# Output bias by a dot product on VectorE and ScalarE instead of sixteen small matmuls, and z of tiles 0 and 1 scaled ahead of x

### What does this kernel compute?

```python
inv = rsqrt(bn_var + 1e-5)
h = (x - bn_mean) * (bn_gamma * inv) + bn_beta       # x: 8 x 256 x 80 x 80
X = rfft2(h, norm='ortho')
h = irfft2(X * (alpha_real + 1j * alpha_imag), s=(H, W), norm='ortho')
res2 = h
t = conv1x1(h, pi_w, pi_b)
y = gelu(dwconv3(t, dw_w, dw_b))                     # depthwise, 3 x 3
y = conv1x1(y, fpw_w, fpw_b)
y = gelu(conv1x1(y, ffn1_w, ffn1_b))                 # 256 to 512 channels
y = conv1x1(y, ffn2_w, ffn2_b)                       # 512 to 256
h = conv1x1(y, po_w, po_b) + res2
out = conv1x1(h, post_w, post_b) + x
```

### What was edited?

ffn2_b is spread to a row over all partitions by two matmuls with an identity that GpSimd makes, and copied by ScalarE. VectorE multiplies po by this row, ScalarE sums each row of the product and adds po_b; the result, in a high and a low part, is laid in two spare columns behind tile 0 of the inputs of the post stage, so that post of it comes out in a spare column of out_ps. ScalarE adds post_b when it takes tile 0. For tiles 0 and 1, ScalarE now scales z out of PSUM and adds the shift, and VectorE then adds the scaled x. In VectorE's order, split_g1(2) comes one tap earlier and split_g2(2, 1) ahead of res_low(6).

The diff, without the declarations of semaphores:

```diff
@@ -48,8 +48,10 @@
 CONV_STEPS = KC * len(TAPS)
 PASSES = [(0, 0), (1, 0), (0, 1)]
 FIRST_LATE = 7
+Z_FIRST = 2
 RES_PARTS = [KC] * 2 + [1] * (TILES - 2)
 ADD_BY_DMA = TILES - 2
+BIAS_COLUMNS = 2
 EPS = 1e-5
 BN_STEPS = 4 + KC + 1 + 2 * 3 + 4
 
@@ -139,7 +141,10 @@
         late_rows = [t1_sb[:, k, 1 + TILE_AT[FIRST_LATE]:, :].rearrange("p r w -> p (r w)") for k in range(KC)]
         raw2 = late_rows[0][:, 0:raw_w2.shape[1]]
         r_post, r_po, r_ffn2 = views(raw2, [(KC, C), (KC, C), (KC, E2)])
-        r_p, r_pi = views(late_rows[1][:, 0:2 * KC * C], [(KC, C), (KC, C)])
+        r_p, r_pi, po_ffn2 = views(late_rows[1][:, 0:3 * KC * C], [(KC, C), (KC, C), (KC, C)])
+        ffn2_b_all = late_rows[1][:, 3 * KC * C:3 * KC * C + C]
+        ident = late_rows[1][:, 3 * KC * C + C:3 * KC * C + C + 128]
+        po_dot = sb("po_dot", [128, KC])
         acc_sb = sb("acc_sb", [128, 2, KC, PAIR_PX])
         g1_h = sb("g1_h", [128, KC, NPX], f32r)
         g1_l = sb("g1_l", [128, KC, NPX], f32r)
@@ -162,7 +167,7 @@
         z_ps, t1_ps, f1_ps = banks("z_ps"), banks("t1_ps"), banks("f1_ps")
         out_ps2 = ctx.enter_context(nc.psum_tensor("out_ps", [128, 2, BANK], f32))
         out_ps = [out_ps2[:, c, :] for c in range(2)]
-        b_out_ps = out_ps[0][:, 0:2 * KC]
+        b_out_ps = [ps[:, npx(0):npx(0) + 1] for ps in out_ps]
 
         def b1_part(q):
             return t1_ps[1][:, q * 2 * KE:(q + 1) * 2 * KE]
...
@@ -343,7 +351,10 @@
                 wait_slot(pe, xw_loaded, t)
                 rows = TILE_ROWS[t] // GROUPS
                 for c in range(first, stop):
-                    wait_for(pe, res2_done, t - 1, KC, 1 + c)
+                    if t - 1 < Z_FIRST:
+                        wait_for(pe, affine_done, t - 1, KC, 1 + c)
+                    else:
+                        wait_for(pe, res2_done, t - 1, KC, 1 + c)
                     z = z_ps[c][:, 0:npx(t)].rearrange("p (e n) -> p e n", e=2)
                     for g in range(GROUPS):
                         for e in range(2):
@@ -378,6 +389,7 @@
                 if t == 0 and first == 0:
                     pe.wait_ge(b1_taken, 2)
                     pe.wait_ge(p_copied, 1)
+                    pe.wait_ge(row_spread, 1)
                 wait_for(pe, g1_h_done, t, 1, 1)
                 wait_for(pe, g1_l_done, t, 1, 1)
                 for c in range(first, last):
@@ -396,25 +408,16 @@
                 if t == 0:
                     pe.wait_ge(post_split, 2)
                     pe.wait_ge(w2_split, 2)
-                    pe.wait_ge(b_out_taken, 1)
+                    pe.wait_ge(bias_h_done, KC)
+                    pe.wait_ge(bias_l_done, KC)
+                columns = npx(t) + (BIAS_COLUMNS if t == 0 else 0)
                 for c in range(KC):
                     if t - 1 < ADD_BY_DMA:
                         wait_for(pe, out_taken, t - 1, KC, 1 + c)
                     else:
                         pe.wait_ge(out_added, KC * (t - 1 - ADD_BY_DMA) + 1 + c)
-                    mov = [[m[:, t % RES_SLOTS, k, 0:npx(t)] for m in (res_h, res_l)] for k in range(KC)]
-                    products(out_ps[c][:, 0:npx(t)], [chunk(post_hl, k, c) for k in range(KC)], mov, True, False)
-
-
-            def make_b_out():
-                pe.wait_ge(p_copied, 1)
-                pe.wait_ge(w2_split, 1)
-                for o in range(KC):
-                    for i, (w, b) in enumerate(((r_p, "ffn2_b"), (r_post, "po_b"))):
-                        for q in range(KC):
-                            last = mm(b_out_ps[:, 2 * o:2 * o + 1], w[:, q, o * 128:(o + 1) * 128], v(b, q),
-                                      start=(i == 0 and q == 0), stop=(i == 1 and q == KC - 1))
-                last.then_inc(b_out_made, 1)
+                    mov = [[m[:, t % RES_SLOTS, k, 0:columns] for m in (res_h, res_l)] for k in range(KC)]
+                    products(out_ps[c][:, 0:columns], [chunk(post_hl, k, c) for k in range(KC)], mov, True, False)
 
             def w2_stage(t):
@@ -447,6 +450,16 @@
                               start=True, stop=True)
                 last.then_inc(b1_made, 1)
 
+
+
+            def make_row():
+                pe.wait_ge(ident_set, 2)
+                pe.wait_ge(vecs_loaded, 16)
+                pe.wait_ge(t1_taken, KC)
+                for q in range(KC):
+                    last = mm(f1_ps[0][:, q * 128:(q + 1) * 128], v("ffn2_b", q).to_broadcast([128, 128]), ident,
+                              start=True, stop=True)
+                last.then_inc(row_made, 1)
 
             def make_p(k):
                 pe.wait_ge(raw2_loaded, 16)
@@ -489,11 +502,11 @@
             z_stage(2, 1, 2)
             make_w2(0)
             make_w2(1)
+            make_row()
             z_stage(3, 0, 1)
             w1_stage(0, 0, 3)
             z_stage(3, 1, 2)
             w1_stage(0, 3, KE)
-            make_b_out()
             t1_stage(2)
             z_stage(4)
             t1_stage(3)
@@ -530,11 +543,19 @@
                 activation(bn[:, unused, :], bn[:, var, :], ACT.Gelu)
 
-            def affine(t):
-                if not exists(t):
-                    return
+
+            def affine_z(t):
                 if t == 0:
                     act.wait_ge(bn_step, BN_STEPS)
+                for k in range(KC):
+                    wait_for(act, z_done, t, KC, 1 + k)
+                    activation(xres_sb[:, t, k, 0:npx(t)].rearrange("p (n e) -> p n e", e=2),
+                               z_ps[k][:, 0:npx(t)].rearrange("p (e n) -> p n e", e=2), ACT.Identity,
+                               bias=bn_col(shift_x, k), scale=bn_col(gain_z, k)).then_inc(affine_done, 1)
+
+            def affine(t):
+                if not exists(t):
+                    return
                 wait_slot(act, x_loaded, t)
                 for k in range(KC):
                     a = x_sb[:, t % X_SLOTS, k, 0:npx(t)]
@@ -601,11 +622,13 @@
             def take_out(t):
                 if not 0 <= t < ADD_BY_DMA:
                     return
-                if t == 0:
-                    act.wait_ge(b_out_taken, 1)
                 wait_slot(act, out_stored, t - 2)
                 for k in range(KC):
                     wait_for(act, out_ready, t, KC, 1 + k)
+                    if t == 0:
+                        activation(b_out[:, k:k + 1], b_out_ps[k], ACT.Identity, bias=v("post_b", k)) \
+                            .then_inc(b_out_taken, 1)
+                        act.wait_ge(b_out_taken, k + 1)
                     activation(xres_sb[:, t % 2, k, 0:npx(t)], out_ps[k][:, 0:npx(t)], ACT.Identity,
                                bias=b_out[:, k:k + 1]).then_inc(out_taken, 1)
 
@@ -620,6 +643,22 @@
             def copy_p():
                 act.wait_ge(p_made, 2)
                 activation(r_p[:, :, :].rearrange("p k n -> p (k n)"), p_ps, ACT.Copy).then_inc(p_copied, 1)
+
+
+            def bias_dot():
+                act.wait_ge(po_multiplied, 1)
+                for q in range(KC):
+                    activation(po_ffn2[:, q, :], po_ffn2[:, q, :], ACT.Identity, accum_out=po_dot[:, q:q + 1]) \
+                        .then_inc(po_dotted, 1)
+                for q in range(KC):
+                    act.wait_ge(po_dotted, q + 1)
+                    activation(res_h[:, 0, q, npx(0):npx(0) + BIAS_COLUMNS],
+                               po_dot[:, q:q + 1].to_broadcast([128, BIAS_COLUMNS]), ACT.Identity,
+                               bias=v("po_b", q)).then_inc(bias_h_done, 1)
+
+            def spread_row():
+                act.wait_ge(row_made, 1)
+                activation(ffn2_b_all, f1_ps[0][:, 0:C], ACT.Copy).then_inc(row_spread, 1)
 
             def copy_post():
                 act.wait_ge(raw2_loaded, 16)
@@ -641,9 +680,9 @@
             copy_w1(0)
             copy_w1(1)
             copy_pi()
-            affine(0)
+            affine_z(0)
             res_high(0)
-            affine(1)
+            affine_z(1)
             res_high(1)
             take_t1(0)
             take_t1(1)
@@ -651,6 +690,7 @@
             affine(2)
             copy_post()
             gelu1(0)
+            spread_row()
             copy_w2(0)
             res_high(2)
             copy_w2(1)
@@ -658,6 +698,7 @@
             affine(3)
             affine(4)
             gelu2(0, 1)
+            bias_dot()
             res_high(3)
             take_t1(2)
             take_t1(3)
@@ -754,6 +795,12 @@
                     return
                 for k in range(KC):
                     wait_for(dve, affine_done, t, KC, 1 + k)
+                    if t < Z_FIRST:
+                        wait_slot(dve, x_loaded, t)
+                        y = x_sb[:, t % X_SLOTS, k, 0:npx(t)]
+                        stt(y, y, bn_col(gain_x, k), xres_sb[:, t, k, 0:npx(t)], ALU.mult, ALU.add) \
+                            .then_inc(res2_done, 1)
+                        continue
                     wait_for(dve, z_done, t, KC, 1 + k)
```

(45 more changed lines are left out.)

### What did one profiled run look like?

One profiled execution on the slowest core, in us unless ns is written; L12 is line 12 of the kernel. 1 busy time (PEld: TensorE's weight loads), 2 busy tenths in 40 slices (PEclk: granted clock), 3 DMA queues, 4 the chain that ended last, 5 costly groups with the idle time before them and its releaser, 6 DMA issues.

```text
span 259.0 us, 3630 instructions; the slowest of 8 cores (257.7 to 259.0 us)
## 1 busy us (share of the span) xinstructions
PE 252.6 (98%) x1306; PEld 220.9 (85%) x1306; DVE 221.7 (86%) x340; ACT 176.5 (68%) x261; POOL 16.1 (6%) x21
## 2 busy tenths in 40 slices
PE   7989899999999999999999999999999999999995
PEld 4778799988888988988889889888888888888895
DVE  2569999999999999989799799797996999978332
ACT  4469798869559587697595875975857575656450
POOL 1000000002100101001001001010010010101000
PEclk9999999999999999999999999999999999999999
DMA  6999464023575461571743705107023052344521
GB/s 144 291 313 319 169 158 157 3 84 45 132 153 156 75 201 37 79 233 4 155 154 54 199 0 80 76 0 152 3 40 112 0 78 77 49 129 102 140 90 51
DMA packets 14520, 29.07 MB, mean 112 GB/s; under 512 B 1167, under 2 KB 12295, under 8 KB 14375
## 3 DMA queue, kind: packets, MB, share of 16 engines
q1 hardware_dynamic: 10960, 22.97, 28.1%
q0 software_dynamic: 3264, 5.74, 14.7%
q10 hardware_dynamic: 279, 0.14, 0.2%
HBM read 22.29 MB, written 6.55 MB: 111 GB/s over the span
## 4 chain that ended last, share of the span: by engine, by line
PE 87%; DMA 4%; DVE 3%; ACT 2%; SPq 1%; issue 1%
PE out_ps L330 40%; PE f_ps L330 27%; PE t_ps L330 12%; PE z_ps L350 7%; DMA x_sb<-in_x 4%; DVE acc_sb L797 2%; PE out_ps L415 1%; ACT x_sb L541 1%; ACT acc_sb L569 0%; ACT acc_sb L579 0%; ACT t_sb L567 0%; SPq L249 0%; SPq L279 0%; DVE g_l L804 0%; SPq L278 0%
## 5 line engine op out<-in xcount | busy, mean ns | idle before, releaser
L797 DVE SCALAR_TENSOR_TENSOR acc_sb<-t_sb,vecs,acc_sb 128x480 f32<-128x480 f32 (+1 forms) x224 | 139.7, 688 | 0.6 <-ACT acc_sb L569 0.6
L595 ACT ACTIVATE g_sb<-f_ps,b 128x480 f32<-128x480 f32 (+1 forms) x56 | 35.6, 638 | 37.4 <-PE f_ps L330 37.2
L811 DVE TENSOR_TENSOR g_l<-g_sb,g_h 128x960 fp32r<-128x960 f32 (+1 forms) x28 | 31.0, 1108 | 18.2 <-ACT g_h L599 18.2
L330 PE MATMUL f_ps<-g_h,w_h 128*128 128x480 f32 (+1 forms) x112 | 42.4, 378 | 0.5 <-DVE g_l L804 0.4
L330 PE MATMUL f_ps<-g_h,w_l 128*128 128x480 f32 (+1 forms) x112 | 41.4, 370 | 0.0
L330 PE MATMUL out_ps<-g_l,w_h 128*128 128x480 f32 (+1 forms) x112 | 41.4, 369 | 0.0
L330 PE MATMUL out_ps<-g_h,w_l 128*128 128x480 f32 (+1 forms) x112 | 41.3, 369 | 0.0
L330 PE MATMUL f_ps<-g_l,w_h 128*128 128x480 f32 (+1 forms) x112 | 41.3, 369 | 0.0
L330 PE MATMUL out_ps<-g_h,w_h 128*128 128x480 f32 (+1 forms) x112 | 41.2, 368 | 0.0
L350 PEld LDWEIGHTS z_ps<-toep_sb,xw_sb 120*128 120x128 f32 (+1 forms) x224 | 27.1, 192 | 3.3 <-issue 1.4
L350 PE MATMUL z_ps<-toep_sb,xw_sb 120*128 120x120 f32 (+1 forms) x224 | 27.8, 275 | 1.4 <-DVE x_sb L760 1.0
(11 more groups left out here) (78 smaller groups left out, 350.4 us busy)
## 6 DMA issues: line engine op xcount, KB each, us to landing
xw_sb<-in_xw SPq DMA_DIRECT2D x12, 512.0 KB, 5.5
x_sb<-in_x SPq DMA_DIRECT2D x12, 480.0 KB, 6.3
out<-xres_sb SPq DMA_DIRECT2D x12, 480.0 KB, 2.9
xres_sb<-in_x POOLq DMA_DIRECT2D x11, 480.0 KB, 6.0
t_sb<-in_raw_w SPq DMA_DIRECT2D x1, 1024.0 KB, 13.4
xw_sb<-in_xw SPq DMA_DIRECT2D x2, 320.0 KB, 5.5
x_sb<-in_x SPq DMA_DIRECT2D x2, 320.0 KB, 6.3
g_sb<-in_raw_w SPq DMA_DIRECT2D x2, 256.0 KB, 4.1
```

What stands on the lines that cost most here:

```text
L330: ins = mm(dst, stat[i][a], mov[i][b], start=(first and i == 0 and p == 0), stop=(last and i == n - 1 and p == len(PASSES) - 1))
L595: activation(g2_sb[:, c, 0:npx(t)], f1_ps[c % 2][:, 0:npx(t)], ACT.Gelu, bias=b1[:, c:c + 1]).then_inc(gelu2_done, 1)
L797: stt(a, t1_rows(tiles, k, dh, dw), tap_w(dh, dw, k), a, ALU.mult, ALU.add) \
L811: tt(g2_l[:, two, 0:npx(t)], g2_sb[:, two, 0:npx(t)], g2_h[:, two, 0:npx(t)].bitcast(f32), ALU.subtract).then_inc(g2_l_done, 1)
```

### How fast was the old version?

| | before |
|---|---|
| time, median of 3 runs | 261.18 us |
| the profiled execution | 260.81 us |
| its span, slowest core | 259.0 us |
| TensorE busy | 252.6 us (98%) |
| VectorE busy | 221.7 us (86%) |
| ScalarE busy | 176.5 us (68%) |
| granted TensorE clock, all cores | 1.0 |

### Did it help?

The kernel now needs 0.75% more time.

The changed kernel takes 262.89 us, the median of 11 runs (261.85 to 265.48), against 261.09 us for the kernel before in the same comparison: ratio 1.0075, interval 1.0053 to 1.0097, or 1.96 us slower. Its profiled execution took 261.97 us, with spans of 259.7 to 260.2 us.

The account below looks back on a forecast made before the run. The prediction took TensorE, 98% busy, to set the time, but VectorE the stretch before w1 of tile 1. 0.75 us saved, 1.23 added, less 0.1 slack: about 0.4 us slower, 261.6 us, range 260.0 to 262.5.

Parts of the forecast that it names:

- TensorE can't keep what it saves: Around w1 of tile 1, VectorE works without a gap from 27.68 to 50.3 us, so the 1.84 us off TensorE is lost.
- the 0.75 us expected from scaling z ahead: At tile 1, VectorE starts when x lands, 0.75 us earlier, and TensorE and the taps that follow move with it.
- 0.1 us of slack: At 50.3 us, before w1 of tile 1 starts at 50.53, 0.1 us of slack was taken off the added time.
- TensorE's waits before 30 us, 3.3 us: Five small waits of TensorE before 30 us, 3.3 us in all, were called nearly all its idle time.
- The price on VectorE and ScalarE: Before w1 of tile 1, products add 0.68 us, small subtractions about 0.15, ScalarE's delays 0.4: 1.23 us added.

### Why was the prediction wrong?

The forecast was 261.6 us, 0.4 slower, with a range to 262.5; measured were 262.89 us, 1.96 slower by the ratio of 1.0075 (1.0053 to 1.0097). Slower by over 0.5% had been given a chance of 0.13. The direction held, and so did the reason why TensorE can't keep what it saves. Three things failed: the 0.75 us expected from scaling z ahead did not reach the kernel's time, a declaration in the diff that was read as free cost 0.66 us, and 0.1 us of slack was not there.

Below, an undisturbed core is one whose mean granted clock was at least 0.998, and g1 is the input of the w1 stage, which VectorE completes by subtracting its high part.

**The main cause.** The bias work went from TensorE, which had 1.84 us to save, to VectorE and ScalarE, whose joint chain already decided when TensorE goes on with tile 1. From VectorE's subtraction for g1 of tile 0 to that of tile 1 the kernel before took 20.09 us on the median core and the changed one 21.24. It stayed 21.24 when either other part of the change was undone, and 20.09 when either of them was put alone into the kernel before. These 1.15 us passed whole to TensorE, whose w1 of tile 1 starts 1.37 to 1.40 us after the beginning of that subtraction on every core of both kernels.

The second cause is 0.66 us that have nothing to do with the computation: a new 8-byte tensor moved the buffers behind it by 32 bytes. Between w1 of tile 1 and z of tile 7 another 0.16 us were lost (36.45 to 36.61 us). With the small tensor allocated last it was 36.54 there, so 0.07 of them go with the addresses too. The other 0.09 stayed when VectorE's share of the bias was left out, and neither z ahead alone (36.44) nor the moved buffers alone (36.46) show them. They lie with the rest of the bias part or with the new order of VectorE's subtractions for tile 2, which no run tried alone.

Between the two profiled executions the start gained 0.11 us. The sum, 1.15 and 0.66 and 0.16 less 0.11, is 1.86 us; the spans of the median cores, 258.16 and 260.10 us, differ by 1.94, and by the measured ratio the change cost 1.96.

**That TensorE can't keep what it saves: right.** With the sixteen matmuls left out of the kernel before and nothing put in their place, the time did not fall (ratio 1.0011, 0.9983 to 1.0039). 1.26 us came back as waits for VectorE: 1.0 us for the low part of tile 3 and 0.26 for a sum of x and z. A busy share of 98% did not say that TensorE alone was the bound there, only that VectorE's queue and TensorE's were nearly equally long. The forecast also took TensorE's waits before 30 us, 3.3 us, for nearly all its idle time; the span exceeds its busy time by 6.4 us, and 2.9 of them lie behind its last matmul.

**The price on VectorE and ScalarE: right in sum.** Forecast were 1.23 us (0.68 for the products, 0.15 for the small subtractions, 0.4 for ScalarE), measured 1.15: by the rows 0.68, 0.19 and 0.27. ScalarE's part came whole from the copy of the row, which took it 0.26 us ahead of tile 2. Its sums ahead of tile 3 cost VectorE nothing, but only because VectorE came late as well: with VectorE's share left out only 0.44 us came back, as VectorE then waited 0.41 us there for ScalarE. Terms of two engines that meet in one wait don't add, and taking away one uncovers the other.

By the Trainium skill, "Advanced Engine Details and Errata", TRN2 Errata, The Read-Write Bubble, the access latency shows as a bubble between instructions on ScalarE and VectorE, and large tiles keep its cost down. The trace agrees: two ScalarE writes of 128x2 took 0.47 us together, where a 128x256 sum took 0.40.

**The slack: a term that was not there.** The forecast took off 0.1 us, as w1 of tile 1 seemed to start a little after VectorE was done. It starts 1.37 to 1.40 us after the beginning of that subtraction on all cores before and after the change, and 1.38 to 1.39 with the sixteen matmuls left out, where TensorE had time to spare. This distance did not shrink.

**The 0.75 us from scaling z ahead: the first step that failed.** What VectorE does was forecast rightly. In the kernel before, it added z and x of tile 1 0.85 us after x had landed, in the changed one 0.09 us after (median cores). Done alone in the kernel before, scaling z ahead shortened the undisturbed cores by 0.60 us on average (258.99 to 258.39). The step that failed is the one from there to the kernel's time, which stayed where it was (ratio 1.0010, 0.9987 to 1.0033).

The time is that of the slowest of eight cores. With z ahead the addition needs z of tile 1 early, and on a core where TensorE was granted half clock just there (0.50 from 16 to 18 us) the second half of z came late: the taps began at 19.96 us instead of 18.99. With z ahead alone, cores with such a stretch ended 1.14 us after the undisturbed ones on average (12 cores), in the kernel before 0.48 (30 cores). Two other kernels with x first had 1.41 (5 cores) and 1.80 (3 cores), so this is the likely reason and not a shown one.

In the changed kernel the gain had a second limit: on the two cores that started earliest VectorE waited 0.31 and 0.38 us more for ScalarE, and its 21.24 us became 21.62 and 21.67. And part of the 0.11 us above is luck of the executions compared: x landed at 15.09 us in the one before, at 15.61, 15.64 and 16.10 in three other kernels with x first, and at 15.74 in the changed one.

**The addresses: the term that was missing.** A tile took TensorE 17.49 us after the change and 17.43 before, on all cores. Putting the small tensor last brought back 17.43 us and a ratio of 1.0031; putting such a tensor into the kernel before brought 17.49 and 0.65 us on the undisturbed cores. The diff had the line, and the forecast read it as free.

With the gain of z ahead at nothing and no slack, the forecast's own 1.23 us and the 0.66 of the addresses give 1.89 us, or 263.1 us, near what was measured. That the gain is nothing rests on one comparison, whose interval runs from 0.3 us faster to 0.9 us slower.

### What carries over to other kernels?

An engine at 98% busy is not the bound of a stage where another engine's queue has no gap: leave the work out of the kernel once before moving it, and move it only if that pays. A gain on the average core may not reach the slowest, so ask what the new order makes a disturbed core wait for. Declare a new small tensor behind the large buffers, or compare the steady step before and after.

### What did the runs show that was not expected?

A move of matmul input buffers by 32 bytes cost TensorE 0.06 us in 17.43 (0.35%), on eight cores of every kernel that had it, 0.018 us in w1's 24 matmuls and 0.032 in w2's, the stages that read them. The Trainium skill, "Advanced Engine Details and Errata", Memory Cachelines, SBUF Cachelines, gives a line of 16 bytes; a move by two whole lines would by that rule change nothing. Here it did, and the measurement decides. Whether TensorE's reads themselves or their meeting with ScalarE's and VectorE's accesses to the same buffers cost the time was not tried.

A single core at half clock for some 3 us near the start (granted 0.78, 0.50 and 0.87 in windows of 2 us from 14 us on) ended behind its neighbours: in the profiled execution with z ahead alone, two such cores took 259.2 and 259.3 us where the others had 257.6 to 258.7. The kernel's time is that of the slowest core, so one such core is enough.
